# dt and u staged four partitions apart, rows of C issued later, and GpSimd's last products with C put first

**Profile.** The page is one execution under the profiler, slowest core; times in us unless marked ns, Lnnn a source line. Parts: engine busy times, 40 slices in busy tenths (PEclk is TensorE's granted clock), DMA queues, the critical chain, the costliest instruction groups (busy, mean ns, idle before and its releaser), DMA issues.

```text
span 193.8 us, 2609 instructions
## 1 busy us (share of the span) xinstructions
PE 165.9 (86%) x660; PEld 68.6 (35%) x660; DVE 160.7 (83%) x291; ACT 123.0 (63%) x228; POOL 152.9 (79%) x114
## 2 busy tenths in 40 slices
PE   7998889969549999989977996699968787699892
PEld 5652644323122544423324342223412323232151
DVE  3487899699379999999799499999996999999063
ACT  3779894978438686788946659768347441555310
POOL 1031499999956969999969989999999997776940
PEclk9999999999957999999999999999999999999999
DMA  5969999969999899939994899879988999600101
GB/s 148 279 257 222 223 236 272 283 185 219 261 321 238 241 301 276 263 71 246 272 275 129 274 289 294 244 145 273 295 231 267 281 290 327 238 3 2 54 0 54
DMA packets 20334, 42.54 MB, mean 219 GB/s; under 512 B 2352, under 2 KB 5056, under 8 KB 20192
## 3 DMA queue, kind: packets, MB, share of 16 engines
q1 hardware_dynamic: 20320, 42.38, 78.8%
HBM read 24.48 MB, written 1.38 MB: 133 GB/s over the span
## 4 chain that ended last, share of the span: by engine, by line
DMA 17%; DVE 11%; issue 10%; SPq 7%; POOL 6%; PE 5%; DVEq 0%; POOLq 0%
DMA gates<-g_rows 9%; DMA g_bc<-gates 9%; POOL hc L893 3%; DVE hs L417 3%; DVE xg L428 3%; SPq L228 3%; DVE db L399 2%; PE f_ps L1109 2%; SPq L264 2%; SPq L251 1%; POOL dtv L893 1%; SPq L285 1%; PE y_ps L1158 1%; POOL o L893 1%; DVE yv L436 1%
## 5 line engine op out<-in xcount | busy, mean ns | idle before, releaser
L1109 PE MATMUL f_ps<-xg,wr 128*128 128x512 f32 x128 | 64.1, 629 | 20.0 <-DVE xg L428 20.0
L893 POOL TENSOR_TENSOR hc<-hs,c_row 128x1024 f32<-128x1024 f32 (+1 forms) x32 | 74.6, 2330 | 3.1 <-DVE hs L417 3.0
L417 DVE TENSOR_TENSOR_SCAN hs<-da_ps,db 128x512 f32<-128x512 f32 x64 | 74.6, 1207 | 2.8 <-ACT da_ps L584 2.4
L584 ACT ACTIVATE da_ps<-dt_sp,a_neg 128x512 f32<-128x512 f32 x64 | 42.5, 682 | 18.1 <-DVE hs L417 17.8
L428 DVE TENSOR_TENSOR xg<-g_bc,xn_ps 128x1024 f32<-128x1024 f32 x32 | 38.3, 1203 | 11.8 <-DMA g_bc<-gates 11.7
L893 POOL TENSOR_TENSOR db<-u_sp,b_row 128x512 f32<-128x512 f32 x31 | 39.6, 1277 | 10.5 <-DMA u_sp<-uv 10.4
L1109 PEld LDWEIGHTS f_ps<-xg,wr 128*128 128x128 f32 x128 | 23.1, 195 | 58.6 <-DVE xg L428 36.1
L399 DVE TENSOR_TENSOR db<-u_sp,b_ps 128x512 f32<-128x512 f32 x31 | 21.0, 679 | 0.0
L1118 PE MATMUL s_ps<-hs,cst 128*32 128x512 f32 x128 | 18.9, 604 | 0.0
L1139 PE MATMUL y_ps<-hc,cst 128*32 128x512 f32 x124 | 15.3, 596 | 0.0
L1078 PE MATMUL s_ps<-hpad,wx 128*128 128x512 f32 x24 | 11.1, 605 | 0.0
(11 more groups left out here) (172 smaller groups left out, 241.8 us busy)
## 6 DMA issues: line engine op xcount, KB each, us to landing
g_bc<-gates SPq DMA_DIRECT2D x32, 512.0 KB, 7.2
dt_sp<-dtv SPq DMA_DIRECT2D x32, 256.0 KB, 7.7
u_sp<-uv SPq DMA_DIRECT2D x31, 256.0 KB, 7.9
c_row<-bc SPq DMA_DIRECT2D x6, 256.0 KB, 5.0
x_tok<-in_x SPq DMA_DIRECT2D x4, 256.0 KB, 6.6
wr<-in_w_r SPq DMA_DIRECT2D x1, 1024.0 KB, 8.9
x_ch<-in_xT SPq DMA_DIRECT2D x4, 256.0 KB, 8.8
b_row<-bc SPq DMA_DIRECT2D x3, 256.0 KB, 4.2
```

The lines of the kernel that those rows point to most:

```text
L417: inc(dve.tensor_tensor_scan(hs[:, P % RING, k, :], da_ps[:, k * L:(k + 1) * L], db[:, P % DBR, k, :], 0.0, ALU.mult, ALU.add), "scan_done")
L584: act.activation(dst, src, func, **kw).then_inc(S[name], 1)
L893: pool.tensor_tensor(dst, a, b, op).then_inc(S[name], 1)
L1109: mm = pe.matmul(f_ps[:, :], wr[:, e, :], xg[:, G % XG, k, :], start=False, stop=(e == E - 1))
```

**Timings so far.**

| what | value |
|---|---|
| median of 3 runs (lowest to highest) | 195.29 us (193.48 to 197.56) |
| the profiled execution: its time, its span | 195.62 us, 193.8 us |
| TensorE matmul, busy | 165.9 us (86%) |
| VectorE, busy | 160.7 us (83%) |
| GpSimd, busy | 152.9 us (79%) |
| ScalarE, busy | 123.0 us (63%) |
| DMA: data moved, mean rate | 42.54 MB, 219 GB/s |
| DMA: share of the 16 engines' time taken by packets | 78.8% |

**Reference program.**

```python
xn = _layernorm(x)
# recurrent part, on h = layer_norm(xn) * ln_g + ln_b
x, z, dt_raw, res, Bm, Cm, sg = split(h @ in_proj_w.T)
xc = silu(causal_conv(x, conv_w) + conv_b)          # 4 taps, per channel
dt = softplus(dt_raw)
A = -exp(A_log)                                     # 128 channels x 16 states
for t in range(512):
    hstate = exp(dt[t][:, None] * A) * hstate + (dt[t] * xc[t])[:, None] * Bm[t][None, :]
    y[t] = (hstate * Cm[t][None, :]).sum(-1)
    s[t] = (hstate * sigmoid(sg[t])[None, :]).mean(over channels)
y = group_norm(y + xc * D) * silu(z)
s_out = concat([y, s]) @ out_proj_w.T + res + xn
# experts
gates = softmax(xn @ centroids.T + biases), all but the two largest set to 0
routed = sum_e gates[e] * (xn @ Wr[e].T + br[e])
f = xn + routed + mean_of_two_shared_experts(xn)
out = x + s_out * silu(f)
```

**Modification.** The single tile `duv` holds `dt` and `u` of one sequence instead of two slots each. For all pairs but the first four, a small DMA first copies a pair's 16 rows of both `dt` and `u` (64 KB) into `staged`, every fourth partition from 32 to 95, and one DMA of 512 KB then spreads both from there to `du_sp`. The rows were every second partition of a block of 32 before. The order in SyncE's queue changes with it; the rows of C are issued in the seventh step of a sequence instead of the fifth, and the gates of the next sequence ahead of that step's spread. GpSimd makes `zs` ahead of the input product in the seventh step, and in the last sequence its products with C no longer stand behind `times_g` and `plus_x`, which follow the last of them. Some steps of ScalarE and TensorE move by one or two places.

```diff
-        dtv = sb("dtv", [128, 2 * L])
-        uv = sb("uv", [128, 2 * L])
+        duv = sb("duv", [128, 2, L])
+        dtv, uv = duv[:, 0, :], duv[:, 1, :]
+        staged = sb("staged", [128, 2, L])
...
-        g_rows = sb("g_rows", [E, L])
+        g_rows = staged[0:E, 0, :]
+        br = staged[0:E, 1, 0:D]
...
-        dt_sp = sb("dt_sp", [128, RING, L])
-        u_sp = sb("u_sp", [128, RING, L])
+        du_sp = sb("du_sp", [128, RING, 2, L])
+        dt_sp, u_sp = du_sp[:, :, 0, :], du_sp[:, :, 1, :]
...
+        def wait_spread(eng, P, part):
+            if P < RING:
+                eng.wait_ge(S[f"{part}_in{P}"], 16)
+            else:
+                eng.wait_ge(S[f"du_in{P % RING}"], 16 * (P // RING))
...
-            def spread(dst, src, P, name):
-                n, p = divmod(P, NP)
-                w, j = divmod(p, NQ)
-                rows = src[32 * j + w:32 * j + 32:2, slot(n)].unsqueeze(1)
-                eng.dma_start(dst[:, P % RING, :], rows.to_broadcast([PC, PS, L])).then_inc(
-                    S[f"{name}_in{P % RING}"], 16)
-            def spread_dt(P):
+            eng.dma_start(br, b_r).then_inc(S["br_in"], 16)
+            def channels(P, part):
+                w, j = divmod(P % NP, NQ)
+                return duv[32 * j + w:32 * j + 32:2, part]
+            def spread_first_dt(P):
+                eng.wait_ge(S["dtv_rdy"], 1)
+                eng.dma_start(dt_sp[:, P, :], channels(P, 0).unsqueeze(1).to_broadcast([PC, PS, L])).then_inc(
+                    S[f"dt_in{P}"], 16)
+            def spread_first_u(P):
+                eng.wait_ge(S["uv_rdy"], 1)
+                eng.dma_start(u_sp[:, P, :], channels(P, 1).unsqueeze(1).to_broadcast([PC, PS, L])).then_inc(
+                    S[f"u_in{P}"], 16)
+            def stage(P):
                 eng.wait_ge(S["dtv_rdy"], P // NP + 1)
-                if P >= RING:
-                    eng.wait_ge(S["da_rdy"], 2 * (P - RING + 1))
-                spread(dt_sp, dtv, P, "dt")
-            def spread_u(P):
                 eng.wait_ge(S["uv_rdy"], P // NP + 1)
-                if P >= RING:
-                    eng.wait_ge(S["db_first"], P - RING + 1)
-                    eng.wait_ge(S["db_second"], P - RING + 1)
-                spread(u_sp, uv, P, "u")
+                if P >= 2 * RING:
+                    eng.wait_ge(S[f"du_in{P % RING}"], 16 * (P // RING - 1))
+                eng.dma_start(staged[32 + P % RING:96:4, :, :], channels(P, slice(0, 2))).then_inc(
+                    S[f"staged{P % RING}"], 16)
+            def spread_du(P):
+                eng.wait_ge(S[f"staged{P % RING}"], 16 * (P // RING))
+                eng.wait_ge(S["da_rdy"], 2 * (P - RING + 1))
+                eng.wait_ge(S["db_first"], P - RING + 1)
+                eng.wait_ge(S["db_second"], P - RING + 1)
+                rows = staged[32 + P % RING:96:4, :, :].rearrange("p k t -> p (k t)").unsqueeze(1).to_broadcast(
+                    [PC, PS, 2 * L])
+                eng.dma_start(du_sp[:, P % RING, :, :].rearrange("p k t -> p (k t)"), rows).then_inc(
+                    S[f"du_in{P % RING}"], 16)
...
-            def spread_rows(n):
+            def spread_b_rows(n):
 
                 eng.wait_ge(S["bc_out"], 32 * n)
                 if n > 1:
                 eng.dma_start(b_row[:, slot(n)], bc[n, 0:PS, :].unsqueeze(0).to_broadcast([PC, PS, L])).then_inc(
                     S["b_in"], 16)
                 if n > 1:
+                    eng.wait_ge(S["b1_rdy"], n - 1)
+                else:
+                    eng.wait_ge(S["wx_rdy"], 1)
+                eng.dma_start(b1_row, bc[n, PS:DS, :].unsqueeze(0).to_broadcast([PC, PS, L])).then_inc(S["b1_in"], 16)
+            def spread_c_rows(n):
+                if n > 1:
                     eng.wait_ge(S["hc_rdy"], (n - 1) * NP)
-                eng.wait_ge(S["b1_rdy"], n - 1) if n > 1 else eng.wait_ge(S["wx_rdy"], 1)
-                eng.dma_start(b1_row, bc[n, PS:DS, :].unsqueeze(0).to_broadcast([PC, PS, L])).then_inc(S["b1_in"], 16)
                 for k in range(2):
                     rows = bc[n, DS + PS * k:DS + PS * k + PS, :].unsqueeze(0).to_broadcast([PC, PS, L])
                     eng.dma_start(c_row[:, n % 2, k, :], rows).then_inc(S["c_in"], 16)
 
 
             for P in range(RING):
-                spread_dt(P)
+                spread_first_dt(P)
             for P in range(1, RING):
-                spread_u(P)
+                spread_first_u(P)
+            stage(RING)
             gates_to_dram(0)
-            spread_dt(RING)
-            spread_u(RING)
+            stage(RING + 1)
+            spread_du(RING)
             for G in range(GR):
                 spread_gates(G)
             for P in range(PAIRS):
                 b, p = divmod(P, NP)
-                if p == 4 and b < B - 1:
+                after = b < B - 1
+                if p == 4 and after:
                     rows_to_dram(b + 1)
-                if 0 < P < PAIRS - RING:
-                    spread_dt(P + RING)
-                    spread_u(P + RING)
-                if p == 4 and b < B - 1:
-                    spread_rows(b + 1)
-                if p == 6 and b < B - 1:
+                if p == 5 and after:
+                    spread_du(P + 3)
+                    stage(P + 5)
+                if p == 6 and after:
                     gates_to_dram(b + 1)
-                if p == 7 and b < B - 1:
+                    spread_du(P + 4)
+                    stage(P + 5)
+                    spread_c_rows(b + 1)
+                if p < 4 and P:
+                    spread_du(P + RING)
+                if p < 3 and P:
+                    stage(P + RING + 1)
+                if p == 7 and after:
                     for G in expert_pairs(b, 6):
                         spread_gates(G + GR)
-                if p != 6 or b == B - 1:
+                    spread_du(P + 4)
+                if p != 6 or not after:
                     for G in expert_pairs(b, p):
                         if G + GR < PAIRS:
                             spread_gates(G + GR)
+                if p == 5 and after:
+                    spread_du(P + 4)
+                if p == 7 and after:
+                    stage(P + 5)
+                if p == 4 and after:
+                    stage(P + 4)
+                    stage(P + 5)
+                    spread_b_rows(b + 1)
...
-                    if p == 1 and before:
-                        experts_sigmoid(b - 1)
...
                     if p == 1 and after:
                         h_out(n)
+                    if p == 1 and before:
+                        experts_sigmoid(b - 1)
...
             def softplus(n):
                 pool.wait_ge(S["sp_pos"], n + 1)
                 pool.wait_ge(S["sp_ln"], n + 1)
-                if n > 1:
-                    pool.wait_ge(S["da_rdy"], 2 * NP * (n - 1))
-                    pool.wait_ge(S["uv_rdy"], n - 1)
-                tt("dtv_rdy", dtv[:, slot(n)], spp[:, :], sp[:, :], ALU.add)
+                for P in range(n * NP - RING, n * NP):
+                    pool.wait_ge(S[f"staged{P % RING}"], 16 * (P // RING))
+                if n == 1:
+                    for P in range(RING):
+                        pool.wait_ge(S[f"dt_in{P}"], 16)
+                pool.wait_ge(S["uv_rdy"], n)
+                tt("dtv_rdy", dtv, spp[:, :], sp[:, :], ALU.add)
...
-                if n > 1:
-                    pool.wait_ge(S["db_first"], NP * (n - 1))
-                    pool.wait_ge(S["db_second"], NP * (n - 1))
-                tt("uv_rdy", uv[:, slot(n)], dtv[:, slot(n)], xc[:, slot(n)], ALU.mult)
+                for P in range(n * NP - RING, n * NP):
+                    pool.wait_ge(S[f"staged{P % RING}"], 16 * (P // RING))
+                if n == 1:
+                    pool.wait_ge(S["pe_u0"], 1)
+                    for P in range(1, RING):
+                        pool.wait_ge(S[f"u_in{P}"], 16)
+                tt("uv_rdy", uv, dtv, xc[:, slot(n)], ALU.mult)
...
+                    if p == 6 and after:
+                        z_silu(b)
+                    if P + 2 < PAIRS and not (p == 6 and after):
                         input_product(P + 2)
                     if p == 0 and b > 1:
                         plus_x(b - 2)
                             best_gates(n)
                         if before:
                             y_gate(b - 1)
-                    if p == (6 if after else 3):
+                    if p == 3 and not after:
                         z_silu(b)
-                    if p == (7 if after else 6) and before:
+                    if p == 7 and before and after:
                         times_g(b - 1)
-                    if p == 7 and not after:
-                        plus_x(b - 1)
                     if P < PAIRS - 1:
                         outputs(P)
+                    if p == 6 and after:
+                        input_product(P + 2)
...
             P = PAIRS - 1
```

(49 more changed lines are left out.)

**After the run.** New time over old: 1.048, so slower.

The changed kernel takes 203.75 us (median of 4 runs, 203.0 to 204.34) beside 196.1 us of the kernel before on the same chip: a ratio of 1.048, 95% interval 1.0377 to 1.0582. By the ratio it is slower by about 9.4 us, by the two medians by 7.7. The ratios leave out every run over 1.5% above the fastest of its kernel, so they can differ from those of the medians, by up to 1.2%.

The account below looks back on a forecast made before the run. It took VectorE, GpSimd and the DMA queue as all close to full between start and end, with engines at times waiting for the DMA. The sum was 195.3 - 6 (steps) - 4.5 (end) = 184.8 us, range 178 to 192.

Parts of the forecast that it names:

- 6 us gained in the steps: Loop steps: VectorE's 11.7 us and GpSimd's 10.4 us waits for the DMA shrink, not additively; counted as 6 us.
- 4.5 us at the end: Kernel's end: moving GpSimd's `times_g` and `plus_x` behind the last product with C saves up to 5.4 us, counted 4.5.
- The spreads take less of the DMA's time: Loop's spreads: one merged copy per pair from rows further apart needs less DMA time; part of the 6 us.
- Rows further apart: Spread reads: by the skill's table, rows read before lie on 8 of 16 ports, staged ones on all 16.
- It adds 64 KB of staging to 512 KB: DMA traffic per pair: 64 KB of staging is added to 512 KB; no time was given for it.
- The rival named for slower: SyncE's queue stands still for staging copies at three turns, 5 us each: 206 us; slower by over 2% had chance 0.08.
- The gates arrive earlier: Turns between sequences: gates go ahead of other spreads, shrinking VectorE's 11.7 us wait; part of the 6 us.

**Why the prediction was wrong.**

The prediction said 184.8 us, from 6 us gained in the steps and 4.5 us at the end; the kernel got slower by 4.8%.

**The main cause.** The change gives the DMA more to do and a slower form to do it in. 28 staging copies of 64 KB were added, which cost 7.6 us, and every pair's two spreads of 256 KB became one of 512 KB with rows of 4 KB, which cost 5.6 us; the new order gave 3.7 us back. From 30 to 165 us, most of the loop, the changed kernel moved 243 GB/s where the kernel before moved 253, and it has 1.84 MB more to move. Taken apart, each ratio against the kernel before, with the DMA share (the mean busy share of the 16 DMA engines) and the rate of that stretch:

| kernel | ratio | step | about | DMA share, GB/s |
|---|---|---|---|---|
| new order, two direct copies, no staging | 0.9813 | order of queue and engines, the end included | -3.7 us | 0.97, 255 |
| the same, plus staging copies nobody reads | 1.0200 | the staging copies alone | +7.6 us | 0.95, 248 |
| new order, staged rows, two copies | 1.0196 | the wait for staged rows and the reading of them together | 0 | 0.87, 249 |
| the change: staged rows, one copy | 1.0480 | one copy instead of two | +5.6 us | 0.88, 243 |

(The fourth column is the difference to the ratio above it, or to 1, times 196 us; the intervals of the first three ratios are 0.9751 to 0.9874, 1.0118 to 1.0283 and 1.0133 to 1.0258. By the medians of all runs the steps come to -2.7, +9.0, -2.1 and +3.4 us, so each size is good to some 2 us.) The other way round agrees: one direct copy without staging took 197.53 us beside 196.44, 1.9% above the two direct copies by the medians. That the loop is held by what the DMA delivers is read from these runs; the DMA's share by itself does not show it, since it is lower in the changed kernel (0.88) than before (0.92). TensorE's clock does not explain the loss: in the four runs of the changed kernel its mean granted clock lay between 0.949 and 0.973 of full speed, and the fastest run had 0.958, the slowest 0.973.

**"The spreads take less of the DMA's time": the first step that failed.** From it came the 6 us: the engines' waits for the DMA, 11.7 us for the gates and 10.4 us for `u`, were to shrink. They grew, to 15.6 and 16.8 us. The step was an expectation with no row behind it. One merged copy is no cheaper than two: split into two with all else kept, the changed kernel came down from a ratio of 1.048 to 1.0196; merged with the order kept, the kernel before went up to 1.0442, though there a merged copy also has to wait until both halves of its place are free. At the same DMA share the merged form delivered less: from 30 to 165 us 232 GB/s against 253 in the kernel before (0.92), and 244 against 255 in the new order without staging (0.97). The Trainium skill ("DMA: Bandwidth & Descriptors", Rules for kernel authors) advises to coalesce many small transfers into one large; these runs show the other way for two of 256 KB.

**Rows further apart.** The other ground for that step was that staged rows, every fourth partition, are read with less of the DMA's time than rows two apart. In part this may have held. From 30 to 165 us, with each staging copy issued one step earlier, the merged form moved 248 GB/s from staged rows at a share of 0.94, and 244 at 0.97 from the rows two apart without staging; in two copies it was 253 at 0.94 from staged rows and, with the same staging bytes, 248 at 0.95 from the rows two apart. That agrees in direction with the Trainium skill's port rule ("SBUF — State Buffer", Door 1: the DMA port swizzle), by which DMA bandwidth depends on how many of the 16 ports a copy's partitions reach. No gain in time is seen: staged rows in two copies took the ratio 1.0196, direct rows with the same staging bytes 1.0200. Whatever the reads gain, it did not pay for the staging.

**"It adds 64 KB of staging to 512 KB": the term left out of the sum.** It was named and not priced. 28 copies are 1.835 MB; at the 255 GB/s of the kernel without staging that is 7.2 us, an estimate, against 7.6 us measured. Here bytes added to an almost full DMA cost about what they take at its rate; whether their place among the spreads costs something too was not tried.

**The rival named for slower** was that the queue stands still for a staging copy behind the spreads, at each of the three turns. It was given 206 us, near the time measured, and the traces show the stand-still, in 22 waits of 52.4 us together and not at the turns alone. Yet that price was right by luck: the staging copies cost the 7.6 us when no spread waited for them, and with each staging copy issued one step earlier, which took the queue's wait from 52.4 to 22.3 us, the kernel still took 203.8 us: a spread then needed 8.1 us to land instead of 4.7. The chain of waits runs through the staged copies because the queue waits there; with the wait gone and the copies kept, GpSimd waited 18.6 us for the spreads (16.8 us in the changed kernel).

**"The gates arrive earlier"** held only once the DMA had less to do. With the new order, no staging and two direct copies, VectorE's wait for the gates fell from 11.7 to 5.1 us; in the changed kernel it grew to 15.6 us.

**The end, 4.5 us,** was right in direction and mis-sized. GpSimd's reordering alone in the kernel before gave 0.9%, 1.8 us (interval of the ratio 0.9822 to 0.9996). With GpSimd out of the way, TensorE's sums and expert products held `yv`: VectorE's wait for them fell from 5.2 to 2.8 us with GpSimd's reordering alone, and to 1.5 us in the changed kernel, where TensorE's order changes too. Between the two traces the time from the start of the last pair's scans to the end fell by 3.6 us, from 17.76 to 14.13.

What stays open: why one copy with rows of 4 KB is the slower form; how its cost divides in the old order between the rate and the later issue of a copy that needs both halves free; and whether the wait for staged rows costs something that the reading of them gives back, since no run has the one without the other.

**What to carry to other kernels.**

Where the DMA share stands near its top through the loop (0.92 here), price every added byte at the rate of that stretch before anything else; a staging copy must save more than its own bytes. Merging two copies is not free by itself: try the split form alone. A long wait on the chain need not be the cause: take away the wait and keep the work, and see whether the time moves.

**What the runs showed of the hardware that was not expected.**

- Copies from SBUF to SBUF that repeat each of 16 rows on 8 partitions: with the same order and bytes, 244 GB/s in copies of 512 KB with rows of 4 KB and 255 GB/s in copies of 256 KB with rows of 2 KB, from 30 to 165 us at a DMA share of 0.97, all other traffic included. In the old order it was 232 and 253 GB/s, at 0.92. In single full stretches the two differed more (235 and 264 GB/s) or less.
- A staging copy of 64 KB that nothing waits for cost about 0.27 us of the kernel's time (7.6 us over 28), close to its bytes at 255 GB/s, 0.26 us.
- Issued one step earlier, staging copies held the queue 30 us less, and the spreads behind them took 8.1 us to land instead of 4.7: what the queue no longer waited went into the landing.
